# First attention: subtractions of the second maxima on GpSimd, running sum in two halves, outputs one step later; scaled queries on ScalarE in the front

## The diff under test

The subtractions of all 16 pieces are done by GpSimd, in a loop of its own, with three signals. ScalarE takes no exponential before the transposes, and all three thirds of PT are exponentials. The running sum is two scans, the first of which starts when eight pieces are there. The product oT and the addition of the projection stand in the step after the one where they stood, inside the scaled scores. The projection on TensorE moves likewise, and scores of the batch after next stand ahead of the last third's transposes. ScalarE's effects stand ahead of the probabilities. In the front, ScalarE writes the scaled queries, with a bias scaled beforehand, and the products with the padding mask are gone. The ends of the stage are arranged anew. Small changes of buffers' fill values and signals are left out here.

```diff
-BANKS = [[15, 14, 0], [13, 12, 4], [11, 10, 8], [9, 7, 6, 5], [3, 2, 1]]
+BANKS = [[15, 14, 0], [13, 12, 3], [2, 1, 11, 10], [9, 8, 7], [4, 5, 6]]
...
-            folded = st.step(v.tensor_tensor(v_bias[:], psum[:, V_BANK, 0:D], w("v_b"), ALU.add))
+            st.link(v.tensor_tensor(v_bias[:], psum[:, V_BANK, 0:D], w("v_b"), ALU.add))
+            folded = st.step(v.tensor_scalar(q_bias[:], q_bias[:], -(DK ** -0.5), None, ALU.mult))
...
             def norm_apply(dve, norm, b, u, rows, into, signal):
-                st = Steps(dve, norm["apply_steps"], 1, b)
                 dve.wait_ge(norm["has_rstd"].sem, norm["has_rstd"].done(b))
-                if norm["masked"]:
-                    st.link(nc.vector.tensor_tensor(norm["rstd"][:, u], norm["rstd"][:, u], w("pad_mask"), ALU.mult))
...
                             a.activation(KT[:, bass.ds((b - 2) * ROWS, ROWS)], psum[D:P, QK_BANK, 0:ROWS],
                                          ACT.Identity, bias=k_bias[D:P]).then_inc(at["k_sb"].sem, 1)
+                            a.activation(QT[:, bass.ds((b - 2) * ROWS, ROWS)], psum[0:D, QK_BANK, 0:ROWS],
+                                         ACT.Identity, bias=q_bias[:], scale=-(DK ** -0.5)).then_inc(at["q_sb"].sem, 1)
...
                     def keep_q(b, u):
                         after(dve, "qkv", b)
-                        v.tensor_scalar(QT[:, bass.ds(b * ROWS, ROWS)], psum[0:D, QK_BANK, 0:ROWS],
-                                        q_bias[:], -(DK ** -0.5), ALU.add, ALU.mult).then_inc(at["q_sb"].sem, 1)
...
                 def step(b, u, there):
                     if there(-2):
                         weighted_values(b - 2, u, range(0, H // 2))
+                    if there(-3):
+                        projection(b - 3, 1 - u)
                     if there(1):
                         scores(b + 1, 1 - u, range(2, NB))
                     if there(-2):
                         weighted_values(b - 2, u, range(H // 2, H))
                     if there(-1):
                         transposes(b - 1, 1 - u, (0, 1))
-                    if there(-2):
-                        projection(b - 2, u)
+                    if there(2):
+                        scores(b + 2, u, range(0, 2))
                     if there(-1):
                         transposes(b - 1, 1 - u, (2,))
-                    if there(2):
-                        scores(b + 2, u, range(0, 2))
 
...
                                 Ex[:, u, OFF[j]:OFF[j] + SPAN[j]], S[:, u, OFF[j]:OFF[j] + SPAN[j]], ACT.Exp,
                                 bias=top1[:, u, k:k + 1], scale=-1.0)
+                            if k == HALF - 1:
+                                last.then_inc(e_first.sem, 1)
                     last.then_inc(e_ready.sem, 1)
...
-                def shifted_exponentials(b, u):
-                    act.wait_ge(y_used.sem, y_used.done(b))
-                    act.wait_ge(t_ready.sem, t_ready.done(b, before=1))
-                    for j in range(LONG, NQ):
-                        at = OFF[j] // QB
-                        last = a.activation(S2[:, WIDE_OFF[j]:WIDE_OFF[j] + SPAN[j]], Z[:, OFF[j]:OFF[j] + SPAN[j]],
-                                            ACT.Exp, bias=top2[:, at:at + 1], scale=-1.0)
-                    last.then_inc(s2_ready.sem, 1)
-
...
-                        a.activation(mine, psum[:, bank:bank + 2, :], ACT.Copy if c == 2 else ACT.Exp,
-                                     scale=1.0 if c == 2 else -1.0).then_inc(p_ready.sem, 1)
+                        a.activation(mine, psum[:, bank:bank + 2, :], ACT.Exp, scale=-1.0).then_inc(p_ready.sem, 1)
 
                 def step(b, u, there):
                     if there(0):
                         roots(b, u)
                     if there(1):
                         exponentials(b + 1, 1 - u)
+                    if there(0):
+                        effects(b, u)
+                    if there(-1):
+                        probabilities(b - 1, 1 - u, (0, 1))
                     if there(-2):
                         inverse_sums(b - 2, u)
                     if there(-1):
-                        shifted_exponentials(b - 1, 1 - u)
-                        probabilities(b - 1, 1 - u, (0,))
-                    if there(0):
-                        effects(b, u)
-                    if there(-1):
-                        probabilities(b - 1, 1 - u, (1, 2))
+                        probabilities(b - 1, 1 - u, (2,))
...
+                def shifted_scores(b, u):
+                    pool.wait_ge(y_used.sem, y_used.done(b))
+                    for c, part in enumerate((range(0, HALF), range(HALF, LONG), range(LONG, NQ))):
+                        pool.wait_ge(t_ready.sem, t_ready.done(b, c, before=1))
+                        wait_apart(pool)
+                        for j in part:
+                            at = OFF[j] // QB
+                            last = g.tensor_scalar(S2[:, WIDE_OFF[j]:WIDE_OFF[j] + SPAN[j]], Z[:, OFF[j]:OFF[j] + SPAN[j]],
+                                                   top2[:, at:at + 1], None, ALU.subtract)
+                        last.then_inc((s2_short, s2_mid, s2_ready)[c].sem, 1)
+
+                def step(b, u, there):
+                    shifted_scores(b, u)
+                return step
...
                 def masked_scores(b, u):
                     dve.wait_ge(e_ready.sem, e_ready.done(b, before=2))
-                    dve.wait_ge(y_used.sem, y_used.done(b, before=2))
                     for n, bank in enumerate(BANKS):
                         dve.wait_ge(s_ready.sem, s_ready.done(b, n))
                         wait_apart(dve)
...
                         last.then_inc(top_ready.sem, 1)
 
                 def running_sums(b, u):
-                    st = Steps(dve, scale_steps, 2, b)
-                    dve.wait_ge(e_ready.sem, e_ready.done(b))
-                    dve.wait_ge(root_ready.sem, root_ready.done(b, before=2))
-                    st.link(v.tensor_tensor_scan(
-                        Ex[:, u, 0:PACKED][:, ::-1], no_reset[:, ::-1], Ex[:, u, 0:PACKED][:, ::-1],
-                        0.0, ALU.mult, ALU.add))
+                    st = Steps(dve, scale_steps, 3, b)
+                    for part, ready in zip(PARTS, (e_first, e_ready)):
+                        dve.wait_ge(ready.sem, ready.done(b))
+                        sums = Ex[:, u, part][:, ::-1]
+                        st.step(v.tensor_tensor_scan(sums, no_reset[:, part][:, ::-1], sums, 0.0, ALU.mult, ALU.add))
+                    st.wait()
 
                     v.reciprocal(scale[:, u, 0:HALF], Ex[:, u, 0:OFF[HALF] + 1:PAIR])
                     st.link(v.reciprocal(scale[:, u, HALF:], Ex[:, u, OFF[0]:OFF[HALF - 1] + 1:OFF[0]]))
...
                 def distances(b, u):
                     v.scalar_tensor_tensor(Y[:, u], Y[:, u], 1e-20, distance, ALU.max, ALU.mult).then_inc(y_ready1.sem, 1)
 
-                def scaled_scores(b, u):
+                def scaled_scores(b, u, outputs_there):
                     st = Steps(dve, shift_steps, 4, b)
-                    dve.wait_ge(s2_mid.sem, s2_mid.done(b, before=1))
                     dve.wait_ge(s2_ready.sem, s2_ready.done(b, before=1))
                     for n, part in enumerate(PARTS):
                         dve.wait_ge(te_ready.sem, te_ready.done(b, n))
                         st.step(v.scalar_tensor_tensor(Z[:, part], Y[:, u, part], 1e-5, S[:, u, part], ALU.max, ALU.mult))
+                    if outputs_there:
+                        heads_outputs(b - 2, u)
                     for n, part in enumerate(PARTS):
                         st.wait(n + 1)
                         st.step(v.tensor_reduce(least[:, part.start // QB:part.stop // QB],
...
                     v.tensor_tensor_scan(top2[:, ::-1], restart[:, ::-1], least[:, ::-1], 0.0,
                                          ALU.add, ALU.min).then_inc(y_used.sem, 1)
                     st.end()
-
-                def shifted_scores(b, u):
-                    dve.wait_ge(y_used.sem, y_used.done(b))
-                    dve.wait_ge(t_ready.sem, t_ready.done(b, 0, before=1))
-
-                    def shift(j):
-                        at = OFF[j] // QB
-                        return v.tensor_scalar(S2[:, WIDE_OFF[j]:WIDE_OFF[j] + SPAN[j]], Z[:, OFF[j]:OFF[j] + SPAN[j]],
-                                               top2[:, at:at + 1], None, ALU.subtract)
-
-                    for j in range(HALF):
-                        shift(j).then_inc(s2_short.sem, 1) if j == HALF - 1 else shift(j)
-                    dve.wait_ge(t_ready.sem, t_ready.done(b, 1, before=1))
-                    for j in range(HALF, LONG):
-                        last = shift(j)
-                    last.then_inc(s2_mid.sem, 1)
+                    if outputs_there:
+                        added(b - 2, u)
...
                 def step(b, u, there):
                     if there(-1):
-                        scaled_scores(b - 1, 1 - u)
```

(82 more changed lines are left out.)

## The program it belongs to

```python
hid = _layernorm(low + sqrt_beta ** 2 * high + x, ln_w, ln_b)
q, k, v = (proj(q_w, q_b), proj(k_w, k_b), proj(v_w, v_b))
scores = jnp.einsum('bhqd,bhkd->bhqk', q, k) / jnp.sqrt(jnp.float32(dk))
p_ = jax.nn.softmax(jnp.where(mask, scores, -1e+32), axis=-1) * mask
distcum = jnp.cumsum(p_, axis=-1)
disttotal = p_.sum(-1, keepdims=True)
dist = jax.lax.stop_gradient(jnp.sqrt(jnp.clip((disttotal - distcum) * pos, 0.0)))
total_effect = jnp.clip(jnp.exp(dist * gamma), 1e-05, 100000.0)
scores = jnp.where(mask, scores * total_effect, -1e+32)
p = jax.nn.softmax(scores, axis=-1)
out = jnp.einsum('bhqk,bhkd->bhqd', p, v)
return out.transpose(0, 2, 1, 3).reshape(b, s, d) @ out_w.T + out_b
```

## The kernel as it stood

| what | value |
|---|---|
| median of three runs | 900.73 us (899.12 to 901.83) |
| profiled execution, its own time | 898.46 us |
| its span | 896.5 us |
| busy, TensorE matmul | 715.3 us (80%) |
| busy, VectorE | 711.0 us (79%) |
| busy, ScalarE | 577.3 us (64%) |
| busy, GpSimd | 115.4 us (13%) |
| steady attention, from one running sum to the next (283.28 to 303.97 us) | 20.7 us |
| running sum of a batch | 4.69 us |
| front, from one scaled query to the next (54.53, 59.95, 65.87 us) | 5.4 and 5.9 us |

### Profiler output for the unedited kernel

The page is one execution under the profiler, slowest core; times in us unless marked ns, Lnnn a source line. Parts: engine busy times, 40 slices in busy tenths (PEclk is TensorE's granted clock), DMA queues, the critical chain, the costliest instruction groups (busy, mean ns, idle before and its releaser), DMA issues.

```text
span 896.5 us, 18003 instructions
## 1 busy us (share of the span) xinstructions
PE 715.3 (80%) x5372; PEld 582.9 (65%) x5382; DVE 711.0 (79%) x2286; ACT 577.3 (64%) x1349; POOL 115.4 (13%) x115
## 2 busy tenths in 40 slices
PE   7888873787667777777767999999868989778787
PEld 5766563676666666667655767677656666657676
DVE  5788678889999999999965777777658888666774
ACT  2555366789999999999843566566536666543332
POOL 2111200000000000000003111111116556200000
PEclk8999985788998899999889999999979999779998
DMA  4305000001000000000111000000000000000001
GB/s 155 129 23 200 3 8 6 2 7 9 7 7 7 7 6 6 6 6 3 21 39 36 1 1 0 0 0 0 1 1 1 0 0 1 1 1 1 0 0 48
DMA packets 55670, 16.80 MB, mean 19 GB/s; under 512 B 51344, under 2 KB 53520, under 8 KB 54864
## 3 DMA queue, kind: packets, MB, share of 16 engines
q1 hardware_dynamic: 55632, 16.34, 7.8%
HBM read 6.89 MB, written 1.05 MB: 9 GB/s over the span
## 4 chain that ended last, share of the span: by engine, by line
DVE 36%; PE 25%; issue 14%; ACT 9%; POOL 2%; DVEq 1%; ACTq 0%; POOLq 0%
DVE Ex L909 8%; DVE S L900 3%; PE psum L739 3%; PE psum L1658 3%; DVE S L943 3%; PE psum L711 3%; DVE least L930 2%; DVE Z L927 2%; DVE Wn L1248 2%; DVE wtop L1247 2%; PE psum L1383 2%; PE psum L1094 2%; PE psum L1098 2%; DVE Ex L919 2%; PE psum L1402 2%
## 5 line engine op out<-in xcount | busy, mean ns | idle before, releaser
L711 PE MATMUL psum<-QK,Qd 128*128 (+12 forms) x512 | 99.5, 351 | 34.1 <-DVE top L900 34.1
L711 PEld LDWEIGHTS psum<-QK,Qd 128*128 128x128 f32 x512 | 91.7, 229 | 46.7 <-DVE top L900 30.4
L739 PE MATMUL psum<-PT,Vm 128*128 128x128 f32 (+1 forms) x512 | 97.9, 349 | 10.6 <-issue 5.9
L1223 POOL TENSOR_TENSOR Wn<-Wn,winv 128x1024 f32<-128x1024 f32 x16 | 30.4, 1901 | 492.8 <-DVE winv L1258 492.8
L739 PEld LDWEIGHTS psum<-PT,Vm 128*128 128x128 f32 x512 | 81.1, 205 | 17.8 <-issue 8.9
L808 ACT ACTIVATE Ex<-S,top 128x256 f32<-128x256 f32 (+15 forms) x256 | 80.0, 396 | 17.0 <-DVE top L900 16.8
L818 ACT ACTIVATE Ex<-Ex,scale 128x256 f32<-128x256 f32 (+15 forms) x256 | 78.1, 399 | 11.3 <-DVE Ex L919 11.3
L900 DVE CUSTOM_DVE_ANT_0 S<-psum,causal 128x256 f32<-128x256 f32 (+15 forms) x256 | 61.2, 296 | 24.0 <-PE psum L711 17.0
L909 DVE TENSOR_TENSOR_SCAN Ex<-tables_sb,Ex 128x2176 f32<-128x2176 f32 x16 | 75.0, 4686 | 1.8 <-ACT Ex L808 1.8
L723 PE MATMUL psum<-W,S 128*128 128x128 f32 x384 | 56.5, 306 | 3.5 <-DVE S L943 2.2
L723 PEld LDWEIGHTS psum<-W,S 128*128 128x128 f32 x384 | 51.1, 162 | 5.7 <-DVE S L943 2.6
(11 more groups left out here) (280 smaller groups left out, 1727.9 us busy)
## 6 DMA issues: line engine op xcount, KB each, us to landing
tables_sb<-tables SPq DMA_DIRECT2D x1, 2176.0 KB, 8.3
chunks<-x_chunks SPq DMA_DIRECT2D x16, 128.5 KB, 2.1
Qd<-S SPq DMA_DIRECT2D x2, 1024.0 KB, 4.9
Vm<-S SPq DMA_DIRECT2D x2, 1024.0 KB, 4.6
Qd<-QK SPq DMA_DIRECT2D x128, 8.0 KB
W<-weights SPq DMA_DIRECT2D x1, 1842.0 KB, 12.6
Vm<-V SPq DMA_DIRECT2D x32, 32.0 KB, 2.3
out<-h_all SPq DMA_DIRECT2D x1, 768.0 KB, 3.9
```

Of the source, the lines that this page charges most:

```text
L711: last = t_.matmul(psum[:, (u * NB + n) % 2, at:at + SPAN[j]], Qd[:, u, j].rearrange("p h q -> p (h q)"), QK[:, bass.ds(b * ROWS, SPAN[j]) ...
L739: last = t_.matmul(psum[:, 6 + u, kb * P:ROWS], vm[kb], mine, start=(h == 0 and kb == 0), stop=(h == H - 1 and kb == 0), skip_group_check= ...
```

## On the chip

New time over old: 1.0055, so slower.

| | before | after |
|---|---|---|
| median of 20 runs | 900.07 us | 904.11 us |
| ratio after to before, 95% interval | | 1.0055 (1.0037 to 1.0072) |
| profiled execution, its own time and its span | 898.46, 896.5 us | 904.42, 902.5 us |
| end of the front (VectorE begins on the tables) | 106.84 us | 97.04 us |
| second maxima of batch 0, start | 147.64 us | 138.08 us |

The kernel became slower by half a per cent. The rows add up: 9.6 us are gained ahead of batch 0, 11.7 us are lost over fourteen batches, 2.7 us gained in the last one, 6.0 us lost between the last maxima and the next stage, 0.6 us lost behind it. That makes the 6.0 us between the two spans.

What follows compares the result with a forecast made beforehand. The prediction took VectorE to set the pace in steady attention, before and after. From 900.7 us it took 26 us for about 13.5 batches and 5.5 us for the front, giving 869 us, range 856 to 885.

Steps and rivals of the forecast that it cites:

- the 18.7 us forecast: Steady attention: one batch would take 18.7 us, 1.9 us less than before, worth 26 us over about 13.5 batches.
- VectorE would come to 18.4 us a batch: Steady attention: without the twelve subtractions (2.3 us a batch), with 0.1 us for the split sum, VectorE takes about 18.4 us.
- GpSimd needs 5 to 8 us and fits into the period: Steady attention: GpSimd's sixteen subtractions, 2176 columns, take 5 to 8 us from the next batch's masking and fit the period.
- 0.2 us for operations that exclude each other: Steady attention: VectorE's scans may wait under GpSimd operations, as a four-column copy did; 0.2 us allowed.
- TensorE's wait before the projection shrinks, and its chain of scores, transposes, probabilities and values is nearly as long as 18.4 us: Attention on TensorE: the wait, 16.4 us over four cases, shrinks with a one-step-older projection; its sequence nearly reaches 18.4 us.
- The front gives 5.5 us: Front: VectorE loses scaled queries and mask products, ScalarE gains queries; 0.35 us counted over 16 batches, 5.5 us saved.
- The end of the attention at zero: End of attention: its changed arrangement was put at zero gain or loss.
- The strongest way to slower: Attention: GpSimd and two-input VectorE operations exclude each other, the last subtraction delays batches; 21.3 us, near 905 us; slower: 0.06.

## Afterwards

### Why the prediction was wrong

The main cause: GpSimd's subtractions took 9.6 to 15.8 us a batch where 5 to 8 were forecast, and both the next scaled scores and the last transposes wait for their end. With only 16 columns of each piece subtracted the kernel took 869.67 us instead of 904.11. So relieving VectorE (93.49 to 79.42 us busy in 100) bought nothing. The steady batch went from 20.6 us to between 21.2 and 22.6 us instead of the 18.7 us forecast, and with it the front's gain of some 10 us was lost. There is a second loop, the outputs one step later, with TensorE's idle time ahead of the values and a lowered clock behind it: with the subtractions back on VectorE and ScalarE, one scan and the old grouping, the kernel still took 906.93 us where the new front alone took 890.44. Each is enough where the other is absent, since GpSimd's subtractions in the old order gave 921.32 us, and in the changed kernel they overlap. The second costs that much only with subtractions of full length in its chain: with 16 columns of each piece the mean batch was 20.0 us in the same order. That this kernel took 869.67 us and the forecast was 869 is luck, because its batches took 20.0 us and not 18.7, and the front gave more than forecast.

Point by point:

- **VectorE would come to 18.4 us a batch.** Right as a sum: with most of GpSimd's columns left out two batches took 18.3 us. It wasn't the bound.
- **GpSimd needs 5 to 8 us and fits into the period.** This step failed first. Free, its sixteen pieces took 9.62 us (329 ns for 16 columns, 928 ns for 256, so 2.5 ns a column); the estimate leaned on an operation of another form. And the fit was asked against the period only. Z has one buffer, so the next scaled scores wait for the last piece: 15.2 us on GpSimd and 6.1 us from its end to its next start make 21.3 us. Nine of fourteen batches follow this (21.2 to 22.0 us).
- **0.2 us for operations that exclude each other.** Mis-sized, and looked for on the wrong engine. The scans lost at most 0.5 us a batch; GpSimd lost 5.5 where it met three of VectorE's operations. Its 224-column piece took 2.58 us under a scan and 0.85 us free, and in the old order its 240-column piece took 4.85 us under a scan of 4.80. The page "SBUF — State Buffer" of the Trainium skill, section "SBUF: two separate sides", says that a GpSimd operation that reads SBUF and a VectorE operation with two SBUF inputs lock a shared pair of ports for a whole instruction, so that the loser fully blocks. The traces agree. Yet the blocking isn't the whole cause: with the four longest pieces on ScalarE none was blocked (762 ns for 192 columns), and the kernel took 911.41 us.
- **TensorE's wait before the projection shrinks, and its chain of scores, transposes, probabilities and values is nearly as long as 18.4 us.** The wait did shrink, from 16.4 us over four cases to nothing. But idle time doesn't vanish with the wait that showed it. With the subtractions on VectorE and ScalarE 2.9 us of it stood directly ahead of the values, where the granted clock in some batches then fell to 0.62 and sixteen products took 4.5 us instead of 2.9. Behind them stand the projection, the addition and the next scores. The chain was sized too short, and the forecast had no term for its clock: with most of GpSimd's columns left out the mean batch was 20.0 us, with the subtractions elsewhere 21.9. In the kernel without GpSimd's subtractions, neither the old places of ScalarE's effects and the last transposes (908.57 us) nor the projection put ahead of the values besides (910.78 us) opened this loop.
- **The front gives 5.5 us.** Right in direction, too small: it ended 9.8 us earlier in the two traces (4 to 11 us over all traces with it), and alone it made 890.44 us of 901.34, ratio 0.9861.
- **The end of the attention at zero.** It cost: the last batch came 2.7 us sooner, but from the last maxima to the next stage it took 16.1 us instead of 10.1, a net loss of 3.3 us. With the subtractions on VectorE and ScalarE in the new order that stretch was 18.0 us, so it is long without GpSimd's subtractions too.
- **The strongest way to slower,** GpSimd and VectorE excluding each other, 21.3 us a batch and 905 us, is what the kernel showed in its mechanism, for nine of fourteen batches. That 904.11 us lies so near is partly luck: the mean batch was 21.7 us, the front gave 9.8 us instead of 5.5, and the end cost 3.3 us. A loop of engine time plus waits had been written down there and given 0.06, though nothing in the rows spoke against it; what failed is the weight.

What stays open: how the second loop would behave with a full clock throughout, since no kernel here kept TensorE busy in the gap. Two single batches hint at it. In the kernels of 908.57 and 906.93 us one batch each had the first half of the values and the next scores both fast, and these took 20.3 and 20.6 us where the others took 21.3 to 23.0; so most of the second loop's cost looks like the lowered clock. Of the 16.5 us that the later outputs and the new end cost together, the two traces put 16.7 us into the fourteen batches and 1.7 us into the end. (The trace of the front alone is that kernel's slowest run, 894.53 us, with a front that ended 6.6 us later; that makes up the difference.)

### What to carry to other kernels

Before work moves to an idle engine, write down the loop that it closes: its time by its own operation's price, plus everything from its last result back to its next start, buffer by buffer; if a tile is single, that sum is the period. Price it also beside the operations that it will meet: here GpSimd lost up to 5.5 us a batch by them and VectorE up to 0.5. When a wait is taken away from an engine that has idle time, ask where the idle time lands next, because here it landed ahead of the products that the next batch waited for. A saved 2.3 us on the busiest engine is worth its face value only if every other loop was measured shorter.

### What the hardware showed that was not expected

- GpSimd's subtraction of a column scalar costs 329 ns for 128x16 and 2.5 ns for each further column up to 256 (928 ns), for pieces that begin while VectorE runs neither a scan nor the distances.
- Under a scan, which has two SBUF inputs, a GpSimd piece that has begun ends only after the scan has (2.58 us and 4.85 us for 0.85 and 0.89 us of work); beside the masked scores (one input in PSUM) the pieces kept their free time.
- What stands behind TensorE's idle gap pays for it: with 4.1 us ahead of the projection the values ran at 1.00 and in 2.9 us; with 2.9 us directly ahead of the values they ran at 0.62 and in 4.5 us, or, in four of twelve batches, at full clock with the next scores at a lowered one (0.59, 4.4 us for twenty products).
